# Causal part of a two-stage attention kernel: value product moved into the next step, k and v stored by dimension

### Which function is being tuned?

```python
x = x + jnp.tanh(g_xattn[0]) * xattn(layernorm(x), ctx, mask, ...)
h = layernorm(x)
gating = softmax(h @ W_gate.T)                  # 16 heads
indicator = one_hot(argmax(gating), 16); top1 = max(gating, keepdims=True)
q, k, v = split(h @ W_qkv.T, 3)                 # each (B, T, 16 heads, 16 dims)
k_shared = einsum('bth,bthd->btd', indicator, k)
v_shared = einsum('bth,bthd->btd', indicator * top1, v)
att = causal_softmax(einsum('bhqd,bkd->bhqk', q, k_shared) / sqrt(16))
y = einsum('bhqk,bkd->bhqd', att, v_shared)
x = x + jnp.tanh(g_ffn[0]) * y
```

### Which lines change?

Three things change. First, the value product of a batch is issued in the following causal step, between the second and the third score block, and its copy out of PSUM follows the second exponential there; on ScalarE the copy of the maxima now stands ahead of the copy of q's high level. Second, the projected k and v are laid out by dimension, then head: their weights are copied in that order (two copies in place of one), and the sum over heads reads contiguous elements. Third, the output gate is multiplied into v in the instruction that already applies the gating value, and the multiply of the reciprocals by the gate is gone.

```diff
-        kv_sel = sb("kv_sel", [P, 2, H, DF])
+        kv_sel = sb("kv_sel", [P, 2, DF, H])
...
 # TensorE, causal_step
                     if live(nxt):
                         f_max_scores(nxt, n)
+                    if n == 1 and live(before):
+                        f_value_product(before)
                     if n == 2 and live(new):
                         f_turn_x(new)
...
-                if live(s):
-                    f_value_product(s)
...
 # ScalarE, copy_ffn_weights
-                        copy(wfT[:, :, part * C:(part + 1) * C],
-                             psum[:, BANK_D, :].rearrange("p (c o) -> p c o", c=PT)).then_inc(S["wf_copied"], 1)
+                        for c in range(PT):
+                            copy(wfT[:, c, part * C:(part + 1) * C].rearrange("p (d h) -> p h d", h=H),
+                                 psum[:, BANK_D, c * C:(c + 1) * C].rearrange("p (h d) -> p h d", h=H))\
+                                .then_inc(S["wf_copied"], 1)
...
 # ScalarE, causal_step
+                    if n == 1 and live(before):
+                        act.wait_ge(S["f_pv_done"], before.times(1, 1))
+                        copy(pvf_out[:, :], psum[:, BANK_PV, :]).then_inc(S["f_pv_copied"], 1)
...
                     copy(qf_f[:, :], psum[:, BANK_C, 0:PT * T]).then_inc(S["f_q_copied"], 1)
-                    act.wait_ge(S["f_q_copied"], new.times(1, 1))
-                    if new.c >= 1:
-                        last = new + -1
-                        act.wait_ge(f_levels_out[last.slot()], last.uses(PT * DMA, PT * DMA))
-                    copy(qf_lev[:, 0, :], qf_f[:, :]).then_inc(S["f_q_high"], 1)
...
                     copy(maxf_rows[:, :], psum[0:MAX_LEVELS * H, bank_max_f[1], 0:P // 2].bitcast(BF16))\
                         .then_inc(S["f_maxT_copied"], 1)
-                if live(s):
-                    act.wait_ge(S["f_pv_done"], s.times(1, 1))
-                    copy(pvf_out[:, :], psum[:, BANK_PV, :]).then_inc(S["f_pv_copied"], 1)
+                if live(new):
+                    act.wait_ge(S["f_q_copied"], new.times(1, 1))
+                    if new.c >= 1:
+                        last = new + -1
+                        act.wait_ge(f_levels_out[last.slot()], last.uses(PT * DMA, PT * DMA))
+                    copy(qf_lev[:, 0, :], qf_f[:, :]).then_inc(S["f_q_high"], 1)
...
 # VectorE, finish
-                if part == 1:
-                    chain.passed(mark)
-                    return chain.mark(v.tensor_scalar(recip_fg[:, :], recip_f[:, :], gates[:, 1:2], None, ALU.mult))
...
 # VectorE, causal_step
-                    v.tensor_tensor(kv_sel[:, :, :, :], psum[:, BANK_A, :].rearrange("p (k h d) -> p k h d", k=2, h=H),
-                                    chosen[:, :].unsqueeze(1).unsqueeze(3).to_broadcast([P, 2, H, DF]), ALU.mult)\
+                    v.tensor_tensor(kv_sel[:, :, :, :], psum[:, BANK_A, :].rearrange("p (k d h) -> p k d h", k=2, h=H),
+                                    chosen[:, :].unsqueeze(1).unsqueeze(2).to_broadcast([P, 2, DF, H]), ALU.mult)\
...
                     kv = chain.mark(v.tensor_reduce(out=kv_one[:, :, :],
-                                                    in_=kv_sel[:, :, :, :].rearrange("p k h d -> p k d h"),
+                                                    in_=kv_sel[:, :, :, :],
                                                     op=ALU.add, axis=AX.X))
-                norm = finish_part(1, norm)
...
-                    v.tensor_scalar(vf_cols[:, nxt2.slot(RING), 0:DF], kv_one[:, 1, :], gate_sum[:, 1:2], None, ALU.mult)
+                    v.tensor_scalar(vf_cols[:, nxt2.slot(RING), 0:DF], kv_one[:, 1, :], gate_sum[:, 1:2], gates[:, 1:2],
+                                    ALU.mult, ALU.mult)
...
-                finish_part(2, norm)
+                finish_part(1, norm)
```

More of the change, by code:

```diff
@@ L219, in flamingo_kernel @@
         recip_f = sb("recip_f", [P, H])
-        recip_fg = sb("recip_fg", [P, H])
         y_f = sb("y_f", [P, C])
@@ L740, in cross_step @@
                         if ffn_weights_due(s + -1) is not None:
-                            pe.wait_ge(S["wf_copied"], PT + ffn_weights_due(s + -1))
+                            pe.wait_ge(S["wf_copied"], min(PT * (ffn_weights_due(s + -1) + 1), 3 * PT + 1))
                         turn_outputs(out_b)
@@ L1189, in finish @@
                 if part == 1:
-                    chain.passed(mark)
-                    return chain.mark(v.tensor_scalar(recip_fg[:, :], recip_f[:, :], gates[:, 1:2], None, ALU.mult))
-                if part == 2:
                     if b.c + 4 >= B:
@@ L1198, in finish @@
                     v.tensor_tensor(y_f[:, :].rearrange("p (g j d) -> p j g d", g=GROUPS, j=GROUPS), rows[:, :, :, 0:DF],
-                                    recip_fg[:, :].rearrange("p (j g) -> p j g", j=GROUPS).unsqueeze(3)
+                                    recip_f[:, :].rearrange("p (j g) -> p j g", j=GROUPS).unsqueeze(3)
                                     .to_broadcast([P, GROUPS, GROUPS, DF]), ALU.mult).then_inc(S["f_y_ready"], 1)
```

### What did one profiled run look like?

How to read it: one execution, slowest core, us unless ns; L and a number is a source line. 1 busy time by engine, 2 the same in 40 slices (tenths; PEclk the granted TensorE clock), 3 DMA queues, 4 the chain that set the end, 5 groups by cost and what they waited for, 6 DMA issues and landing times.

```text
span 429.4 us, 9273 instructions
## 1 busy us (share of the span) xinstructions
PE 374.4 (87%) x3206; PEld 168.6 (39%) x3206; DVE 342.9 (80%) x881; ACT 271.3 (63%) x620; POOL 167.2 (39%) x298
## 2 busy tenths in 40 slices
PE   4546879999999999999999969997999999999863
PEld 2222323333343333333333334344455456545431
DVE  5468768999998899998999924167999999999941
ACT  2321148888888888888888727654556565656532
POOL 1774134243432343243400010113565666566533
PEclk9999999999999999999999969899999999999986
DMA  4498786978755667655444002202233234233300
GB/s 125 126 185 186 126 201 151 208 149 158 183 144 123 137 157 173 141 128 126 124 115 83 3 2 56 56 2 56 65 103 97 69 100 106 69 81 105 90 26 24
DMA packets 61173, 46.82 MB, mean 109 GB/s; under 512 B 19174, under 2 KB 56504, under 8 KB 61128
## 3 DMA queue, kind: packets, MB, share of 16 engines
q1 hardware_dynamic: 59876, 45.65, 45.8%
q10 hardware_dynamic: 1252, 0.59, 0.5%
HBM read 27.84 MB, written 17.92 MB: 107 GB/s over the span
## 4 chain that ended last, share of the span: by engine, by line
PE 54%; ACT 12%; issue 9%; DVE 8%; DMA 6%; POOL 5%; SPq 4%; ACTq 0%; POOLq 0%; DVEq 0%
PE psum L660 10%; PE psum L617 8%; PE psum L760 8%; ACT probs L925 4%; PE psum L792 4%; PE psum L772 4%; DMA pairs<-qk_levels 3%; DVE neg_max L1108 3%; PE psum L796 3%; POOL qk_f L511 3%; PE psum L818 3%; POOL qk_rest L517 2%; PE psum L811 2%; ACT qk_raw L862 2%; PE psum L677 2%
## 5 line engine op out<-in xcount | busy, mean ns | idle before, releaser
L1108 DVE TENSOR_REDUCE neg_max<-psum 128x2 f32<-128x512 f32 x256 | 168.1, 684 | 22.8 <-PE psum L617 21.4
L925 ACT ACTIVATE probs<-psum 128x512 f32<-128x512 f32 x256 | 148.0, 598 | 36.9 <-PE psum L645 33.9
L617 PE MATMUL psum<-stacks 54*128 54x256 bf16 x512 | 101.1, 292 | 7.5 <-DVE neg_max L1108 3.0
L645 PE MATMUL psum<-stacks 56*128 56x256 bf16 x512 | 99.1, 279 | 0.2
L660 PE MATMUL psum<-probs,v_cols 128*32 128x256 f32 x1024 | 82.7, 396 | 5.0 <-ACT pv_out L862 4.8
L617 PEld LDWEIGHTS psum<-stacks 54*128 54x128 bf16 x512 | 30.3, 97 | 86.5 <-issue 42.3
L1209 DVE TENSOR_REDUCE neg_max_f<-psum 128x4 f32<-128x512 f32 x64 | 43.6, 687 | 9.9 <-PE psum L796 9.9
L542 POOL TENSOR_SCALAR_AFFINE_SELECT probs_f<-probs_f 128x512 f32<-128x512 f32 x64 | 40.7, 649 | 21.2 <-ACT probs_f L978 18.4
L511 POOL TENSOR_TENSOR qk_f<-qk_raw,mask_all 128x512 f32<-128x512 f32 x16 | 20.3, 1270 | 72.2 <-ACT qk_raw L862 72.2
L978 ACT ACTIVATE probs_f<-psum 128x512 f32<-128x512 f32 x64 | 36.2, 595 | 5.1 <-PE psum L811 4.9
L760 PE MATMUL psum<-wfT,xnT 128*128 128x512 f32 x64 | 34.0, 656 | 0.3 <-DVE kv_sel L1269 0.3
(11 more groups left out here) (127 smaller groups left out, 571.6 us busy)
## 6 DMA issues: line engine op xcount, KB each, us to landing
stacks<-pairs SPq DMA_DIRECT2D x32, 384.0 KB
pairs<-qk_levels SPq DMA_DIRECT2D x31, 192.0 KB, 2.2
pairs<-qk_levels SPq DMA_DIRECT2D x31, 128.0 KB, 2.1
qf_levels<-qf_lev SPq DMA_DIRECT2D x32, 96.0 KB, 1.9
qf_stack<-qf_levels SPq DMA_DIRECT2D x16, 192.0 KB, 2.9
xs<-in_x SPq DMA_DIRECT2D x16, 128.0 KB, 4.0
ctx<-in_ctx SPq DMA_DIRECT2D x16, 128.0 KB, 2.2
mask_all<-in_mask_Bx1x_fk SPq DMA_DIRECT2D x16, 128.0 KB, 3.8
```

The source lines that it names most:

```text
L617: last = mm(psum[:, bank_max[b.times(H, h) % len(bank_max)], t * C:(t + 1) * C], stacks[first:first + MAX_X, b.slot(RING), 0, h // 2, t * ...
L645: last = mm(psum[:, bank_exp[h % 2], t * C:(t + 1) * C], stacks[first:first + ROWS_X, b.slot(RING), 1, h // 2, t * P:(t + 1) * P], stacks[ ...
L925: nc.scalar.activation(probs[:, quad % 2, j, :], psum[:, bank_exp[e % 2], :], ACT.Exp)\
L1108: v.tensor_reduce(out=neg_max[:, nxt.slot(), h % 2, h // 2 * PT:(h // 2 + 1) * PT], in_=psum[:, bank_max[nxt.times(H, h) % len(bank_max)], ...
```

### How fast was the old version?

| | us |
|---|---|
| median of 3 runs | 431.97 |
| time of the profiled execution | 431.16 |
| its span in the profile | 429.4 |
| TensorE (PE) busy | 374.4 (87%) |
| VectorE (DVE) busy | 342.9 (80%) |
| ScalarE (ACT) busy | 271.3 (63%) |
| GpSimd (POOL) busy | 167.2 (39%) |

### What happened to the run time?

Change in run time: +2.5%.

The changed kernel takes 441.75 us (median of 4 runs, 439.52 to 442.29); the kernel before, beside it, 430.96 us. The ratio is 1.0246 with a 95% interval of 1.0215 to 1.0276: slower by 10.8 us.

A forecast was written before the change was run, and what follows sets the result against it. The prediction took VectorE, nearly full, and TensorE, almost without a gap, to share the 8.31 us causal step. +0.3 us over 13 steps gave +3.9 us, plus perhaps 0.6 for the output copy: about 436.5 us, range 429.5 to 441.

The forecast's parts named there:

- a copy of the output between the last exponentials: Behind the last causal steps: the output copy between the last exponentials adds perhaps 0.6 us to the time.
- 0.13 for the gate multiply: VectorE in a causal step: the separate gate multiply, 224 ns busy, goes away, gaining some 0.13 us with overlap.
- 0.28 for the sum over heads: VectorE in a causal step: the sum over heads, now contiguous, falls from 986 ns to 0.70 us, gaining 0.28 us.
- The wait: Causal step: value product in front makes the fourth score block about 0.75 us later, so VectorE idles some 0.7 us.
- The gains: VectorE in a causal step: what it gets back, 0.13 us from the gate multiply and 0.28 from the sum over heads.
- Net 0.7 - 0.13 - 0.28 = +0.3 us a step: Steady causal step: VectorE's idle time less its two savings lengthens each step by 0.3 us, +3.9 us over 13 steps.

### Why was the prediction wrong?

The change made the kernel slower, 441.75 us after 430.96 us: a causal step of the steady stretch takes 9.20 us instead of 8.31. The main cause is the new place of the value product, ahead of the third and fourth score block and so ahead of q's projection on TensorE, which starts 0.91 us later in the step. With the product and its copy alone put back, and everything else of the change kept, the kernel took 429.62 us and the step was 8.31 us again. With the product moved alone, and k, v and the gate as before the change, it took 452.79 us.

The prediction had the direction right, slower, and it named the wait that the trace shows, VectorE's for the third and fourth score block. It forecast 436.5 us, with 441 as the upper end. It also had the number of steps (13), and for the part behind the last steps it added 0.6 us, for a copy of the output between the last exponentials. That part did grow by 0.6 us, but no run shows that the copy is the reason, so this agreement may be luck. Its sum per step was +0.3 us: 0.7 us of VectorE's wait, less 0.13 for the gate multiply and 0.28 for the sum over heads. Measured was +0.89 us.

- The wait. Forecast some 0.7 us; the waits are 0.59 and 0.20 us, and the fourth reduction of maxima ends 0.91 us later in the step. The product takes 0.99 us in its new place, not the 0.86 that the chain of the kernel before showed for it: there its start overlapped the transpose of the maxima next to it. This term was mis-sized by some 0.2 us.
- The gains. Forecast 0.41 us. The sum over heads gained 0.35 us, more than forecast. From the start of the selection of k and v by the one-hot mask to the end of the k layout, the instructions that write k in bf16 levels for the next scores, however, only 0.11 us were gained (3.22 before, 3.11 after). The rest was swallowed: the last instruction of the layout, on 16 columns, took 0.64 us after 0.54, and the multiply of v that took the gate over 0.37 after 0.22. And 0.11 us were lost ahead of it, between the end of the fourth reduction and the start of the selection (0.65 before, 0.76 after). So of the 0.41 us nothing is left: the fourth reduction ends 0.91 us later in the step, the k layout 0.90.
- The step that failed is the sum "Net 0.7 - 0.13 - 0.28 = +0.3 us a step": VectorE's path was added up from its own durations, and what its instructions save was taken off in full. GpSimd was left out, and VectorE's waits on it were put at nothing. With three GpSimd operations cut short in both kernels, 0.27 us were gained from the selection to the end of the k layout (2.87 in the kernel before, 2.60 in the changed one), where 0.11 were with these operations whole; so even without the waits the gain was less than forecast. The row of the last instruction of the k layout, 0.54 us long, was among those that the prediction rested on, and only its end was used.

What that row meant can be read in the timeline of the kernel before (start, length, engine, line, what):

```profile
333.80 0.18 DVE L1177 TENSOR_TENSOR kf_rest<-kv_one,kf_rows 128x32 f32<-128x32 f32 x1
...
334.28 0.67 POOL L556 TENSOR_TENSOR qf_lev<-qf_rest,qf_lev 128x256 bf16<-128x256 f32 x1 [0.82 <-ACT qf_lev L862]
...
338.51 0.57 PE L769 MATMUL psum<-wgT,xnT 128*128 128x16 f32 x4
```

A subtraction of the same kind on 32 columns takes 0.18 us. The one on 16 columns began at 334.43, inside the GpSimd subtraction that runs from 334.28 to 334.95, and ended at 334.97. Its 0.54 us were for the most part a wait, not work: with that GpSimd operation and its two neighbours cut to 16 columns, the same VectorE instruction took 175 ns in the kernel before and 0.21 us in the changed one.

The Trainium skill has a rule for this: by "SBUF — State Buffer", section "Who interferes with whom", a VectorE instruction with two SBUF inputs contends with a GpSimd instruction that reads SBUF, casts and scalar multiplies can do so in some modes, and a reduction on this chip never does. The traces agree as far as they go: the last subtraction, the cast and the multiply by a scalar stood for 0.54 to 0.68 us where they began inside a GpSimd operation, while the statistics of the layer norm, with a single SBUF input, took 0.41 us both beside the 256-column addition and beside the 16-column one. The reduction from SBUF that can be checked did not wait: in the kernel before, the maximum of the 16 logits began at 335.24, inside the addition of the output (334.90 to 335.62), and took 0.15 us, as it does where the addition is cut short. Nor did every cast wait: in the changed kernel the first cast of the k layout, on 48 columns, took 0.20 us though it began at 342.22, inside GpSimd's first subtraction (342.01 to 342.68). That the reason is a shared port, as the page says, no run here can show.

One such wait stands in every kernel here, and no run cut it short. The subtraction that makes the second level of the maxima, on 16 columns, takes 174 ns where GpSimd is idle, in the last steps, but in the steady steps it lasts until GpSimd's masking of the exponentials ends. In the changed kernel, and likewise at 339.64 in the kernel before (0.48 us):

```profile
339.62 1.22 POOL L541 TENSOR_SCALAR_AFFINE_SELECT probs_f<-probs_f 128x512 f32<-128x512 f32 x2 [2.01 <-ACT probs_f L980]
...
340.32 0.55 DVE L1051 TENSOR_TENSOR maxf_levels<-neg_max_f,maxf_levels 128x16 bf16<-128x16 f32 x1
```

The masking ends at 340.84, the subtraction at 340.87. The selection of k and v comes behind it in VectorE's order, so by these ends it is put off too.

So the chain that set the step ran through an engine that is busy 38% of the time: projection of q on TensorE, copies on ScalarE, first subtraction on GpSimd, a copy, second subtraction on GpSimd, and only with its end the last VectorE instruction of the k layout, which lets the next step's scores start. From the start of the projections to the end of the second subtraction it is 4.75 us before and 4.73 after. The product in front made the projections start 3.76 us after the first score block (339.14 - 335.38) instead of 2.85 (338.51 - 335.66), and the k layout ended 8.52 us after it instead of 7.62: 0.91 and 0.90 us later. It is TensorE's order that delays the projections, and not the copy of the product on ScalarE: that copy ended at 338.32, and ScalarE then stood idle for 0.36 us until TensorE had transposed the x that the projections need. A kernel with the product moved into the next step, but behind q's projection, was not run.

That it is not the third and fourth block alone is shown by a kernel with the product after the fourth block. Its reductions were not delayed at all, and yet it took 447.28 us. Its projections started later still (3.94 us after the first score block), VectorE waited 0.95 us for the transposed outputs, and the k layout again ended 0.03 us after GpSimd's second subtraction.

The waits on these GpSimd operations are somewhat under half of the loss. With the two subtractions and the addition cut to 16 columns, the step was 8.69 us with the change and 8.20 without: 0.49 us remain, so 0.40 of the 0.89 came from the longer waits. The 0.49 were not taken apart by an experiment. The traces of the two kernels with short operations show where they lie: the projection of k and v starts 6.15 us after the first score block with the change and 5.79 without, and from its start to the next first score block it is 2.55 and 2.41 us. With the change the reductions still wait 0.59 and 0.20 us, and this projection waits 0.21 us for the selection.

The other parts of the change are worth nothing by themselves in the steady step, and a good deal with the product moved: 8.31 us with or without them in the old place, but 9.20 instead of 9.89 in the new one. With the gate multiply alone taken out of v again, the kernel took 452.75 us: 16 columns of work, standing for 0.60 us behind a GpSimd subtraction, made the layout miss its place and wait for the next operation, and the step was 9.89 us.

### What carries over to other kernels?

- An instruction that takes several times as long as a larger one of its kind may well be waiting, even where the profile counts it as busy. Look at what runs on the other engines at its end: here GpSimd operations ended 0.02 to 0.04 us earlier.
- Before work is moved forward on an engine that issues in order, follow everything behind it round the loop, through the engines that are seldom busy. TensorE does the same work in both kernels; what came 0.9 us later was q, and with it GpSimd.
- When gains on a path vanish or a small instruction costs several times its length, as with the steps of 8.31, 9.20 and 9.89 us here, look for a slot on another engine that the path has to fit into, and try the kernel with the other side of the contention cut short.

### What did the runs show that was not expected?

- Some small VectorE instructions between SBUF tensors stood still until a GpSimd operation ended: the 16-column subtraction at the end of the k layout took 175 to 206 ns alone and 540 to 680 ns beside one. The time is booked as busy time of VectorE. A reduction of 16 columns and a cast of 48 that began inside one did not stand still.
- A sum over 16 heads took 986 ns with a stride of 64 bytes and 641 ns contiguous. The Trainium skill's "SBUF — State Buffer" says in the note on SBUF cachelines, in the section "Door 1: The DMA port swizzle", that each access that crosses to a new 16-byte line pays a penalty. At a stride of 64 bytes every read does, contiguous fp32 reads only one in four, and the two times agree with that.
- A multiply of 16 columns by two per-partition scalars took 286 ns where GpSimd was cut short, one by a single scalar 222 ns.
